# A graph attention stage: collects and additions one step later, three quads of weighed rows, 40 gather slots for 44

**Profile.** How to read it: one execution, slowest core, us unless ns; L and a number is a source line. 1 busy time by engine, 2 the same in 40 slices (tenths; PEclk the granted TensorE clock), 3 DMA queues, 4 the chain that set the end, 5 groups by cost and what they waited for, 6 DMA issues and landing times. The chain is left out here.

```text
span 1869.5 us, 37035 instructions
## 1 busy us (share of the span) xinstructions
PE 1432.5 (77%) x8212; PEld 957.0 (51%) x8212; DVE 1389.8 (74%) x3708; ACT 756.6 (40%) x2366; POOL 1039.9 (56%) x1187
## 2 busy tenths in 40 slices
PE   1755528757777777787774688999999999999887
PEld 1644527533334333343343456677776777767642
DVE  4878877756555555555574876799999999999967
ACT  0422208541111111111143672465565655655555
POOL 3255500037777777777723707677777777777400
PEclk9555555677776788767767799999999999999995
DMA  4677710147777777777734436466767666667522
GB/s 103 191 173 191 190 45 8 43 147 228 220 230 219 223 223 219 227 220 220 216 109 88 111 94 167 127 195 191 196 191 197 193 192 192 193 189 199 146 76 87
DMA packets 329791, 311.61 MB, mean 167 GB/s; under 512 B 173044, under 2 KB 267150, under 8 KB 328741
## 3 DMA queue, kind: packets, MB, share of 16 engines
q1 hardware_dynamic: 268485, 168.81, 32.0%
q0 software_dynamic: 45328, 123.85, 23.9%
q10 hardware_dynamic: 15808, 17.04, 2.8%
HBM read 230.71 MB, written 78.75 MB: 166 GB/s over the span
## 5 line engine op out<-in xcount | busy, mean ns | idle before, releaser
L1929 POOL DMA_INDIRECT arena<-l_table,src_idx x440 | 465.1, 1057 | 218.0 <-issue 100.6
L1200 POOL DMA_INDIRECT arena<-gcn_table,src_idx x440 | 418.9, 952 | 295.7 <-POOLq L1065 157.4
L1305 PE MATMUL banks<-arena,onehot 128*128 128x272 f32 x880 | 374.1, 555 | 149.9 <-DVE onehot L1316 53.0
L1351 DVE TENSOR_TENSOR acc<-acc,banks 128x272 f32 x440 | 192.7, 438 | 224.2 <-PE banks L1305 218.9
L1305 PEld LDWEIGHTS banks<-arena,onehot 128*128 128x128 f32 x880 | 195.2, 254 | 299.8 <-issue 108.0
L2101 ACT ACTIVATE x<-banks 128x512 f32<-128x512 f32 (+1 forms) x233 | 138.1, 593 | 274.9 <-PE banks L2008 132.5
L1259 ACT ACTIVATE place_ring<-banks,ones 128x512 bf16<-128x512 f32 x110 | 75.6, 687 | 426.7 <-PE banks L1291 425.5
L2002 PE MATMUL banks<-xr_parts,place_ring 128*128 x1320 | 219.9, 276 | 15.6 <-DMA place_ring<-places_d 8.0
L2147 ACT ACTIVATE x<-arena,wbuf 128x64 f32<-128x64 f32 x880 | 222.3, 341 | 2.3 <-PE banks L2071 1.5
L2302 DVE TENSOR_TENSOR acc<-acc,banks 128x264 f32 x440 | 185.1, 421 | 26.5 <-DVE acc L2302 14.4
L2008 PE MATMUL banks<-arena,ident 128*128 128x260 f32 x660 | 200.1, 385 | 0.0
(11 more groups left out here) (394 smaller groups left out, 2352.2 us busy)
## 6 DMA issues: line engine op xcount, KB each, us to landing
onehots_d<-onehot SPq DMA_DIRECT2D x110, 256.0 KB, 2.6
onehot<-onehots_d SPq DMA_DIRECT2D x56, 256.0 KB
acc<-src_rows_d SPq DMA_DIRECT2D x110, 128.0 KB, 3.7
acc<-dst_rows_d SPq DMA_DIRECT2D x110, 128.0 KB, 4.2
places_d<-place_ring SPq DMA_DIRECT2D x110, 128.0 KB, 3.4
place_ring<-places_d SPq DMA_DIRECT2D x110, 128.0 KB
place_ring<-attr_parts_d SPq DMA_DIRECT2D x440, 32.0 KB
x<-onehots_d SPq DMA_DIRECT2D x54, 256.0 KB
```

What stands on the lines that cost most here:

```text
L1200: pool.indirect_dma_start(g_ring[:, t % RING, 0:FEAT], None, gcn_table, bass.IndirectOffsetOnAxis(ap=src_idx[:, t:t + 1], axis=0)).then_in ...
L1305: pe.matmul(bank[u % ACC_BANKS][:, 0:GCN_COLS], onehot[:, u, :], g_ring[:, u, :], start=True, stop=True).then_inc(summed1, 1)
L1351: dve.tensor_tensor(into, into, bank[t % ACC_BANKS][:, 0:GCN_COLS], ALU.add).then_inc(added1, 1)
L1929: pool.indirect_dma_start(slots[:, t % SLOTS, :], None, l3_table, bass.IndirectOffsetOnAxis(ap=src_idx[:, t:t + 1], axis=0)).then_inc(rows ...
```

**Starting point.**

| | before |
|---|---|
| median of three runs | 1870.54 us |
| profiled execution, its own time | 1871.41 us |
| its span | 1869.5 us |
| TensorE busy | 1432.5 us (77%) |
| VectorE busy | 1389.8 us (74%) |
| ScalarE busy | 756.6 us (40%) |
| GpSimd busy | 1039.9 us (56%) |
| mean granted TensorE clock | 0.804 |

**Computes.**

```python
s = x_l[src] + x_r[dst] + e_feat            # 256 features an edge
s = leaky_relu(s, 0.2)
alpha = einsum('ehc,hc->eh', s, att)
amax = segment_max(alpha, dst)
ex = exp(alpha - amax[dst])
denom = segment_sum(ex, dst)
alpha = ex / (denom[dst] + 1e-16)
out = segment_sum(alpha[..., None] * x_l[src], dst)
```

**Modification.** Collects, additions and the rescaling stand one step later. The ring of weighed rows holds three quads instead of two, and weighing waits for the collects of the quad three before. The third quad lies in memory that belonged to four gather slots, so the slots are 40. The last step moves by one.

```diff
-SLOTS = 44
+SLOTS = 40
+ARENA = 44 * 260 + 16
...
-        weighted = xs[:, 2080:2080 + 8 * OUT_COLS].rearrange("p (u f) -> p u f", u=8)
+        weighted = [part.rearrange("p (u f) -> p u f", u=4) for part in (
+            xs[:, 2080:2080 + 4 * OUT_COLS], xs[:, 2080 + 4 * OUT_COLS:2080 + 8 * OUT_COLS],
+            arena[:, SLOTS * L3_COLS:SLOTS * L3_COLS + 4 * OUT_COLS])]
...
-        LAST_STEP = 2 * (QUADS - 1) + 21
+        LAST_STEP = 2 * (QUADS - 1) + 22
...
# TensorE
-                    for q in quads_at(s, 19):
+                    for q in quads_at(s, 20):
                         collect(4 * q)
                         collect(4 * q + 1)
-                    for q in quads_at(s, 20):
+                    for q in quads_at(s, 21):
                         collect(4 * q + 2)
                         collect(4 * q + 3)
...
# ScalarE (beside) and VectorE (weigh)
-                    if q >= 2:
-                        act.wait_ge(collected3, 4 * q - 4)
+                    if q >= 3:
+                        act.wait_ge(collected3, 4 * q - 8)
...
# VectorE
-                    for q in quads_at(s, 20):
+                    for q in quads_at(s, 21):
                         add(4 * q)
-                    for q in quads_at(s, 21):
+                    for q in quads_at(s, 22):
                         add(4 * q + 2)
...
-                    for g in groups_at(s, 19):
+                    for g in groups_at(s, 20):
                         if g >= 1:
                             rescale(g)
```

More of the change, by code:

```diff
@@ L157, in build @@
         tile_onehot = sb("tile_onehot", [IPB, BLOCKS, NODE_TILES])
-        arena = sb("arena", [P, SLOTS * L3_COLS])
+        arena = sb("arena", [P, ARENA])
         item_vals = arena[:, 0:2 * ITEMS * HEADS].rearrange("p (k c) -> p k c", k=2)
@@ L1806, in build @@
         OWN_FIRST = 8
-        slots = arena[:, :].rearrange("p (s f) -> p s f", s=SLOTS)
+        slots = arena[:, 0:SLOTS * L3_COLS].rearrange("p (s f) -> p s f", s=SLOTS)
         xs = flat(x[:])
         soft = xs[:, 0:8 * L3_COLS].rearrange("p (s i f) -> p s i f", s=2, i=4)
-        weighted = xs[:, 2080:2080 + 8 * OUT_COLS].rearrange("p (u f) -> p u f", u=8)
+        weighted = [part.rearrange("p (u f) -> p u f", u=4) for part in (
+            xs[:, 2080:2080 + 4 * OUT_COLS], xs[:, 2080 + 4 * OUT_COLS:2080 + 8 * OUT_COLS],
+            arena[:, SLOTS * L3_COLS:SLOTS * L3_COLS + 4 * OUT_COLS])]
         own_soft_first = xs[:, 2080:2080 + 4 * L3_COLS].rearrange("p (s i f) -> p s i f", s=2, i=2)
@@ L2070, in collect @@
                         pe.wait_ge(own_bent, OWN_FIRST)
-                    pe.matmul(bank[5 + t % 3][:, 0:OUT_COLS], onehots_of(q)[:, t % 4, :], weighted[:, t % 8, :], start=True, stop=True
+                    pe.matmul(bank[5 + t % 3][:, 0:OUT_COLS], onehots_of(q)[:, t % 4, :], weighted[t // 4 % 3][:, t % 4, :], start=True, stop=True
                               ).then_inc(collected3, 1)
@@ L2146, in beside @@
                             d = slice(hd * HEAD_DIM, (hd + 1) * HEAD_DIM)
-                            act.activation(weighted[:, t % 8, d], slots[:, t % SLOTS, d], ACT.Identity,
+                            act.activation(weighted[t // 4 % 3][:, j, d], slots[:, t % SLOTS, d], ACT.Identity,
                                            scale=shares3[:, g % 2, 4 * k + j, hd:hd + 1])
@@ L2152, in shares_beside @@
                     act.wait_ge(deposited3, g + 1)
-                    act.copy(weighted[:, q % 2 * 4:q % 2 * 4 + 4, FEAT:OUT_COLS], shares3[:, g % 2, 4 * k:4 * k + 4, :]).then_inc(beside3, 1)
+                    act.copy(weighted[q % 3][:, :, FEAT:OUT_COLS], shares3[:, g % 2, 4 * k:4 * k + 4, :]).then_inc(beside3, 1)
                 for s in range(LAST_STEP + 1):
@@ L2283, in weigh @@
                         dve.wait_ge(own_dotted, OWN_FIRST)
-                    if q >= 2:
-                        dve.wait_ge(collected3, 4 * q - 4)
+                    if q >= 3:
+                        dve.wait_ge(collected3, 4 * q - 8)
                     at = 4 * q % SLOTS
                     cols = DVE_HEADS * HEAD_DIM
-                    dve.tensor_tensor(weighted[:, q % 2 * 4:q % 2 * 4 + 4, 0:cols].rearrange("p i (h d) -> p i h d", h=DVE_HEADS),
+                    dve.tensor_tensor(weighted[q % 3][:, :, 0:cols].rearrange("p i (h d) -> p i h d", h=DVE_HEADS),
                                       slots[:, at:at + 4, 0:cols].rearrange("p i (h d) -> p i h d", h=DVE_HEADS),
```

**After the run.** Slower: a run takes 11.6% more time than it did.

The changed kernel takes 2090.54 us (median of four runs, 2087.36 to 2090.72) against 1870.94 us in the same session: a ratio of 1.116, 95% interval 1.114 to 1.118. It is 220 us slower. The profiled execution took 2087.36 us, its span is 2085.4 us. Nearly all of the loss is in the stage that the change touches: from its first gather to its last collect it takes 899.1 us for 688.8, which is 210 of the 216 us between the two spans. The other 6 us arose before that first gather (1128.8 us for 1123.2), in layers that the change does not touch.

What follows compares the result with a forecast made beforehand. VectorE was taken to set the pace in the last edge stage. Lost gather lead of 11 to 27 us, less a 3 to 5 us gain, was put at +12 us on 1870: 1882 us, 1862 to 1904 in 8 of 10 cases.

Steps and rivals of the forecast that it cites:

- What bounds the kernel before: Last edge stage: VectorE sets the pace, busy 94.5 of 100 us, its waits for TensorE near 5 us.
- A gain of 3 to 5 us from the collects: TensorE: a collect no longer stands right behind the weighing that feeds it; mostly off the path, 3 to 5 us gained.
- No work is removed or added: Whole change: the work stays the same; one more step in the drain costs about a microsecond.
- VectorE's idle time in 550 us: Last edge stage: mostly the 10.4 us in which one addition follows another at once.
- The loss of lead: Gathers: freed row wanted two steps (5.7 us) on, not four (11 us); costs 0.1 to 0.25 us per quad, 11 to 27 us.
- the sum of the loop from one weighing to the weighing two quads on: Weighing, gathers, sums, collect, addition, weighing: about 11.3 us for two quads, as much as the 11.4 it takes now.
- the second freed slot's row: With 40 slots: asked for by 1505.8, lands near 1507.8 with some 2 us of flight, 2 to 3 us late for TensorE.
- Its last sum: Whole kernel: the 11 to 27 us of lost lead, less the gain of 3 to 5 us, given as +12 us.

**Why the prediction had the direction right and the size wrong.**

The prediction said 1882 us, 12 us slower, and at most 1904; the changed kernel took 2090.54, 220 us slower. The main cause is the four gather slots that it gave up: with 40 slots for 44 and nothing else changed the kernel took 2050.59 us, 177 of the 220.

**What bounds the kernel before, right.** The prediction took VectorE as the pace-setter, busy 94.5 of 100 us and waiting only about 5 us in 550 for TensorE. The runs bear it out: 24 us more of idle time on VectorE, told below, cost 25 us, while TensorE's waits changed place without effect.

**A gain of 3 to 5 us from the collects, wrong.** It did not show. With the later collects, 44 slots and VectorE's tile numbers loaded ahead the kernel took 1875.07 us, a ratio of 1.0009 (0.999 to 1.0027) to before, which leaves room for 2 us of gain at most. TensorE's wait behind the weighing, 18.9 us in 550, went away, and TensorE then waited 23.5 us for room in the banks, up from 5.4, until VectorE's additions were done. All its waits together are 30.6 us for 31.1: the wait had changed its name.

**"No work is removed or added", wrong in effect.** The later collects alone, with 44 slots, cost 25 us (1899.38 us). VectorE's sequencer loads 20 tile numbers before it rescales the sum, behind a wait for the last addition, and the load takes 1.35 us. Before, that addition was done early enough for the load to run under a 1.23 us reduction, leaving 0.45 us of idle time. One step later the addition has only just been issued when the sequencer gets there, no reduction covers the load, and the idle time is 1.6 us: 1.15 us times 21 rescalings is 24 us. Loading the numbers one step earlier took the time from 1899.38 to 1875.07 us, with the kernel before, measured beside each, at 1873.96 and 1872.45. The prediction could have seen the place: it read VectorE's idle time in 550 us as mostly the 10.4 us between additions, but that idle time was 29 us, and 8.5 of it stood ahead of the rescaling.

**The loss of lead, right in mechanism and wrong in size by a factor of ten; it is the main cause.** The 2050.59 us with 40 slots alone show the size, and with all 44 slots but gathers made to wait as with 40 the kernel took 2064.07 us, so it is the later start of the gathers and not the memory or the semaphores. A freed slot is wanted two steps after the weighing and not four. In the changed kernel the gathers end 2.6 us before their rows are used, where they had 5.4 us, and need 2.3 us of flight.

The step that failed is the sum of the loop from one weighing to the weighing two quads on, put at 11.3 us, "as much as the 11.4 it takes now", so that only 0.1 to 0.25 us per quad would be lost. With 40 slots alone that loop took 15.0 us on the mean over 86 quads, and a quad 7.51 us for 5.70. The prediction gave no terms for its 11.3 us. It had found the second freed slot's row 2 to 3 us late before it took that sum, and 1.8 us per quad is what was lost. (Its last sum is loose too: 11 to 27 us less 3 to 5 have their middle at 15 and not at 12, which changes nothing here.)

One turn in the trace of the kernel with 40 slots was 15.18 us: 0.75 us until GpSimd starts, 5.32 us for four gathers, 3.28 us until their rows are added (a flight longer than the median), 5.83 us of VectorE's work, group work included, to the weighing two quads on. The wake-up, the gathers and the flight come to 9.35 us; of the two quads' 11.4 that leaves VectorE 2 us, and in this turn it had nearly three times as much to do there, because a step's work on this engine is one sequence: reduction, scans, additions and scaling all stand ahead of the weighing.

**A second loop was missed.** The prediction followed only the weighing. A slot is freed when ScalarE has copied the shares too, and that copy stands behind the bending of the same step's sums, which need gathered rows themselves. This loop closes in one quad. In the kernel with 40 slots alone the copy was the later of the two releases for 56 of 86 quads, and in the changed kernel for 47 of 86, so it is no side matter. In one turn of the changed kernel the copy ended at 1509.26 us; GpSimd started at 1510.04 and ended its second gather at 1512.24; TensorE could add those rows at 1514.85; ScalarE bent the sums at 1516.12, and the next copy ended at 1516.89: 7.63 us, against a mean of 7.73 per quad. TensorE's clock was low in this turn, two additions of gathered rows took it 1.23 us where 0.60 was usual before the change; over the 47 turns that the copy set, the median is 6.95 us. These are the timeline's rows of it (the first gather's row names TensorE as releaser, but the interval of 0.78 us is the one that follows a copy):

```profile
1509.04 0.22 ACT L2156 COPY x<-wbuf 128x32 f32<-128x32 f32 x1
...
1510.04 0.94 POOL L1932 DMA_INDIRECT arena<-l_table,src_idx  x1 [2.48 <-PE banks L2008]
...
1511.29 0.95 POOL L1932 DMA_INDIRECT arena<-l_table,src_idx  x1 [0.30 <-issue]
...
1514.85 1.23 PE L2011 MATMUL banks<-arena,ident 128*128 128x260 f32 x2
...
1516.12 0.60 ACT L2104 ACTIVATE x<-banks 128x512 f32<-128x512 f32 x1 [2.95 <-PE banks L2011]
...
1516.66 0.23 ACT L2156 COPY arena<-wbuf 128x32 f32<-128x32 f32 x1
```

With the copy moved ahead of the bending the changed kernel took 2046.13 us for 2090.54: GpSimd's waits for that copy fell from 92 to 15 us in 550, the copy was the later release for 8 of 86 quads, and the loop of two quads then set 7.33 us per quad. Two loops of nearly one length lie behind each other, so breaking one gives 44 us and not 200.

**What stays open.** The slots alone and the later collects alone are 177 + 25 = 202 us of the 220. I take the rest to be the collects that now stand behind the late sums, but no run isolates it. Three quads of weighed rows with 44 slots was not tried, so what the third quad does by itself is not shown. The times with 40 slots alone, with the gathers made to wait and with the copy moved are of one execution each, which the differences of 44 us and more outweigh (seven executions of the kernel before lay within 9 us), but not the 13 us between the first two.

**What to carry to other kernels.**

The depth of a ring is not a matter of buffers but of a round trip. Write down everything between the release of a slot and the next release that needs it, on every engine that must release it, in program order and with group work; divide by the number of turns in flight, and compare with the pace. Here a ring shortened by a tenth, from 44 to 40, made each quad of the stage a third longer, 7.51 us for 5.70, while a gather held back as by a ring of 42 cost 25 us in all.

When work moves by a step, look at what stood ahead of it in the engine's program and covered its register loads; here 1.35 us of loads came into the open 21 times. A wait taken from an engine that is not the bottleneck may only change its name, as TensorE's did here.

**What the runs showed of the hardware.**

GpSimd began a gather 0.75 us after the end of the weighing that it waited for (1500.02 to 1500.77, and 1515.20 to 1515.95), and 0.78 us after ScalarE's copy (1509.26 to 1510.04). Wherever it was waiting for them the times are nearly the same: 0.74 to 0.76 us after a weighing in 39 quads of the changed kernel, 0.78 to 0.79 us after a copy in 47. I had seen 0.74 us once and did not count it as a fixed part of every turn.

VectorE's sequencer loaded 20 tile numbers in 1.35 us (19 loads, 1.345 to 1.367). From the end of an addition to a rescaling that first loads them it took about 1.6 us, and 0.2 us when they were loaded before.

TensorE's granted clock followed the waits: in 1250 to 1350 us it was 1.00 before, all of it at the upper level of 2.4 GHz, and 0.88 after, part of it at 1.2 GHz. The addition of gathered rows, which often came right after an idle stretch, took 456 ns on the mean for 383. The Trainium skill, page "TensorE: Matmul & The Clock Gate", section "Part 1: The HAM clock gate", says that idleness lets the clock fall to the lower level; this trace agrees. The clock was 1.00 in 1200 to 1750 us of every run whose rows came in time or nearly so, and 0.90 to 0.95 in the four whose rows came late, so the lower clock goes with the late rows and is not what starts the loss. That it lengthens the loop a little more is likely, but no run isolates how much.
